# Statistics of two normalisations moved from VectorE to accumulated ScalarE passes

## The chip, the cores and the metric

One core of a Trainium2 chip runs the whole program. The metric is the device time of one execution in microseconds, median over runs; lower is better.

## What is computed

Two layers over 8 sequences of 1024 tokens with 128 channels (float32). Each layer normalises its input over the channels (first normalisation), sends it through a state-space block (a projection to 256 channels, a causal convolution over 4 tokens, a recurrence with 16 states per channel, a gate, an output projection) and through a mixture of experts, and adds the product of the two to its input. In layer 1 the gated output of the recurrence is normalised over its 256 channels as well (second normalisation), ahead of the output projection. Cut to what matters:

```python
def _layernorm(x, axis=-1, eps=1e-05):
    m = jnp.mean(x, axis=axis, keepdims=True)
    v = jnp.var(x, axis=axis, keepdims=True)
    return (x - m) / jnp.sqrt(v + eps)
...
        # layer 1's state-space block
        out = ssm_out * gate
        mu = jnp.mean(out, axis=-1, keepdims=True)
        var = jnp.mean(jnp.square(out - mu), axis=-1, keepdims=True)
        out = (out - mu) * lax.rsqrt(var + 1e-05) * ln_g + ln_b
        return out @ W_out.T
...
    xn = _layernorm(x, axis=-1)
    s = _L0_attn_ref(xn, ...)
    g = _silu(_L0_ffn_ref(xn, ...))
    x = x + s * g
    xn = _layernorm(x, axis=-1)
    s = _L1_attn_ref(xn, ...)
    g = _silu(_L1_ffn_ref(xn, ...))
    x = x + s * g
```

## The kernel before, in words

**Bodies and units.** The sequences of both layers are numbered 0 to 15 (0 to 7 are layer 0). The program is a pipeline of bodies numbered -1 to 16, each of 32 units k. In body g the recurrence runs for sequence g: a unit is one state n of one half c of the 256 channels (c, n = divmod(k, 16)). Beside it the same body does the front of sequence g + 1 (convolution, projections, step sizes), the back of sequence g - 1 (gate, output projection, residual) and the loading and first normalisation of sequence g + 2. Body -1 has only front work, body 16 only back work. Each engine walks the units in its own written order and waits on semaphores; the lists FRONT and BACK and the constants E_... and S_... say in which unit an engine issues a piece. Part of the bodies run in hardware loops of two bodies.

**The recurrence.** ScalarE makes the decay of unit k + 3 (`act_core`, L918). PE spreads the B row of unit k + 1 into PSUM (`pe_b`, L884) once scan k - 1 is done. VectorE multiplies it with u (`dve_inject`, L935) and scans (`dve_scan`, L943). POOL multiplies the scan's result with C (`pool_core`, L950), SP loads the C rows three units ahead (L871) behind POOL's product, PE adds the products up into y (`pe_y`, L902, two units behind). VectorE's side work of unit k lies between the injection and the scan of unit k + 1.

**Front and back.** At units 0 and 1 PE transposes the normalised tokens xn (L481), ScalarE takes them out (L584), PE makes the convolution in groups of four matmuls x00, x01, ... (L493), in layer 0 at units 1 and 2, each ahead of that unit's B matmul, in layer 1 at units 4 and 6. The step sizes end in a chain for each half of the channels: ScalarE's Exp and Ln (L623 to L626) at unit 22 (21 in layer 1) and 26, POOL's sum one unit later (L966), ScalarE's Exp (L618) and VectorE's L825 two units later, POOL's sum L969 three, VectorE's clip L828 (layer 1) four units later. x_tok and xn are also buffers of this chain. In layer 1 the experts' blocks run beside: PE's L376 to L390, ScalarE's L402 to L409, each block loaded by SP two units ahead, behind a wait of that unit's C row load; POOL gathers the experts' outputs in units 1 to 4 (L438). PE transposes the gated output back (L986, in units 3, 5, 8 and 10), ScalarE takes it out (L1057), PE projects (L996), VectorE scales with out_r (L1033).

**First normalisation** (`dve_norm`, L694; `act_norm`, L565): at unit 27 VectorE makes the statistics of the 8 token tiles with bn_stats (L698) and bn_aggr (L702), and adds epsilon (L705); at unit 28 ScalarE takes Ln and Exp of it (L569, L571), and VectorE makes -mean * rstd (L708); at unit 29 ScalarE normalises 8 tiles with Identity (L577). PE's transposes wait for all of xn.

**Second normalisation** (`dve_back`, L1013 to L1023): at unit 2 of the body after a layer-1 recurrence VectorE makes bn_stats (L1016) and bn_aggr (L1020) of the gated output and adds epsilon (L1023), ahead of its work on the gate's logits (L750), which frees the side bank that PE's first L986 needs; ScalarE makes Ln and Exp at unit 4 (L1060, L1062). The mean is folded into the projection's weights. `wait_apart` (L294) is a wait and a copy of one element (L298).

## Time and profile before

| | us |
|---|---|
| median of 3 runs | 2486.25 |
| lowest, highest | 2480.49, 2496.74 |
| the profiled execution | 2480.78 |
| its span in the profile | 2478.9 |

The mean granted TensorE clock was 0.868 of 2.4 GHz.

How to read the profile: it is one execution, with times in microseconds from the span's start. A row of the page's first part has an engine's busy time, its share of the span and its instructions. A row of the view by line has line, engine, operation, output and inputs with shapes and count, then busy time and the mean of one in ns, then the idle time of the engine just before and what ended it. A row of a time line has start, duration, engine, line, operation, count, and in brackets the idle time before and its releaser. A row of waits has who waited for whom, total, times and the longest. A row of windows has the stretch and its length, then for PE, PEld (weight loads), DVE (VectorE), ACT (ScalarE) and POOL the busy time and instructions, then the granted clock, the DMA share and GB/s.

### The profile page before, as it was taken

How to read it: one execution, taken by the hardware profiler on the slowest of the kernel's cores; microseconds unless marked ns; L12 is line 12 of the kernel's file. 1: busy time of each engine (PE TensorE's matmuls, PEld its weight loads, DVE VectorE, ACT ScalarE, POOL GpSimd, SP SyncE). 2: the span in 40 equal slices, each digit the busy share in tenths (PEclk: the TensorE clock that was granted, in tenths of full speed). 3: DMA queues.
4: the chain of work that ended last, by engine and by line, in shares of the span. 5: the costliest groups of instructions: out<-in, count | busy, mean ns of one | idle time of the engine just before them, and what ended most of it. 6: DMA issues, size and time to landing. Idle time of an engine off the chain costs nothing.

```text
span 2478.9 us, 33920 instructions
## 1 busy us (share of the span) xinstructions
PE 1983.5 (80%) x10936; PEld 1438.4 (58%) x10936; DVE 2249.2 (91%) x2395; ACT 1388.4 (56%) x2258; POOL 1567.6 (63%) x740
## 2 busy tenths in 40 slices
PE   6787868878787878868698896978979879698685
PEld 3455646555554656555466665656756666576574
DVE  3599999999999999999989989999899898988996
ACT  3555555646555555636457475574755746657452
POOL 0356656666666666667666676766667676666755
PEclk9897989989797989889699897998879989789787
DMA  1333434434333434433466665665556656556573
GB/s 42 110 133 118 149 121 142 138 114 146 128 137 119 145 121 143 138 126 134 152 201 196 195 202 188 195 202 190 194 174 198 210 177 199 179 191 209 180 239 119
DMA packets 189110, 396.16 MB, mean 160 GB/s; under 512 B 20800, under 2 KB 105088, under 8 KB 188928
## 3 DMA queue, kind: packets, MB, share of 16 engines
q1 hardware_dynamic: 182880, 384.63, 47.8%
q0 software_dynamic: 4096, 8.40, 1.1%
q8 instruction: 94, 1.54, 0.3%
q10 hardware_dynamic: 1952, 0.87, 0.1%
q14 instruction: 88, 0.72, 0.1%
HBM read 370.36 MB, written 23.46 MB: 159 GB/s over the span
## 4 chain that ended last, share of the span: by engine, by line
issue 30%; POOL 26%; PE 21%; DVE 17%; DMA 2%; ACT 2%; POOLq 1%; DVEq 0%; SPq 0%; ACTq 0%
POOL weighted L950 19%; DVE hs L943 6%; DVE b_ps L935 5%; PE y_ps L902 4%; PE side_ps L493 4%; PE b_ps L884 2%; POOL g_tok L438 2%; DMA block_x<-sorted_x 2%; POOL sp_t L966 2%; PE side_ps L380 1%; POOL sorted_x L433 1%; PE side_ps L390 1%; PE side_ps L546 1%; PE side_ps L500 1%; PE side_ps L525 1%
## 5 line engine op out<-in xcount | busy, mean ns | idle before, releaser
L950 POOL TENSOR_TENSOR weighted<-hs,c_sb 128x1024 f32<-128x1024 f32 x512 | 1222.0, 2389 | 780.9 <-DVE hs L943 771.2
L943 DVE TENSOR_TENSOR_SCAN hs<-decay,b_ps 128x1024 f32<-128x1024 f32 x512 | 1168.4, 2282 | 33.6 <-POOL weighted L950 13.7
L935 DVE TENSOR_TENSOR b_ps<-u,b_ps 128x1024 f32<-128x1024 f32 x512 | 619.7, 1210 | 102.2 <-PE b_ps L884 94.4
L918 ACT ACTIVATE decay<-dt,A 128x1024 f32<-128x1024 f32 x512 | 585.3, 1146 | 76.8 <-DVE hs L943 76.3
L902 PE MATMUL y_ps<-ident,weighted 128*128 128x128 f32 x4096 | 620.4, 302 | 7.2 <-POOL weighted L950 7.2
L902 PEld LDWEIGHTS y_ps<-ident,weighted 128*128 128x128 f32 x4096 | 553.7, 158 | 99.4 <-issue 33.9
L884 PE MATMUL b_ps<-parts,spread 96*128 96x512 bf16 x1024 | 344.5, 421 | 225.0 <-DVE hs L943 224.9
L884 PEld LDWEIGHTS b_ps<-parts,spread 96*128 96x128 bf16 x1024 | 88.6, 104 | 372.9 <-DVE hs L943 263.0
L493 PE MATMUL side_ps<-xnT,conv_mm 128*128 128x512 f32 x512 | 243.4, 620 | 1.6 <-ACT xl L588 0.8
L588 ACT ACTIVATE xl<-side_ps,conv_b 128x512 f32<-128x512 f32 x64 | 44.0, 688 | 211.7 <-PE side_ps L493 211.7
L493 PEld LDWEIGHTS side_ps<-xnT,conv_mm 128*128 128x128 f32 x512 | 96.9, 199 | 105.9 <-issue 100.6
L390 PE MATMUL side_ps<-block_xT,expert 128*128 128x128 f32 x960 | 141.2, 295 | 12.9 <-ACT block_y L404 12.9
L402 ACT ACTIVATE block_xT<-side_ps 128x128 f32<-128x128 f32 x120 | 33.0, 275 | 194.2 <-PE side_ps L382 136.1
L390 PEld LDWEIGHTS side_ps<-block_xT,expert 128*128 128x128 f32 x960 | 131.1, 212 | 17.0 <-ACT block_y L404 9.3
L376 PE MATMUL side_ps<-ident,block_x 128*128 128x128 f32 x120 | 38.0, 317 | 74.2 <-DMA block_x<-sorted_x 47.6
L409 ACT ACTIVATE values<-side_ps,expert 128x128 f32<-128x128 f32 x224 | 63.6, 366 | 54.0 <-PE side_ps L390 53.7
L409 ACT ACTIVATE keys<-side_ps,expert 128x128 f32<-128x128 f32 x256 | 72.2, 363 | 30.2 <-PE side_ps L390 29.3
L533 PE MATMUL side_ps<-proj_rows,dt_w 64*128 64x512 f32 x64 | 42.6, 750 | 55.0 <-DVE expert L689 55.0
L966 POOL TENSOR_TENSOR sp_t<-sp_t,x_tok 128x1024 f32<-128x1024 f32 x16 | 38.1, 2378 | 76.0 <-ACT sp_t L625 76.0
L380 PE MATMUL side_ps<-expert,keys 128*128 128x128 f32 x512 | 82.2, 314 | 3.0 <-ACT keys L409 3.0
L546 PE MATMUL side_ps<-keys,xnT 128*128 128x512 f32 x128 | 79.1, 703 | 5.4 <-ACT dt L613 3.1
L561 PEld LDWEIGHTS side_ps<-values,expert 128*128 128x128 f32 x512 | 73.2, 206 | 15.0 <-issue 4.2
(168 smaller groups left out, 2745.4 us busy)
## 6 DMA issues: line engine op xcount, KB each, us to landing
c_sb<-c_rows SPq DMA_DIRECT2D x512, 512.0 KB, 3.8
expert<-in_experts SPq DMA_DIRECT2D x120, 578.0 KB, 4.7
block_x<-sorted_x SPq DMA_DIRECT2D x120, 64.0 KB, 3.5
sorted_y<-block_y SPq DMA_DIRECT2D x120, 64.0 KB, 3.6
x_tok<-in_x SPq DMA_DIRECT2D x8, 512.0 KB, 4.5
x_back<-in_x SPq DMA_DIRECT2D x8, 512.0 KB, 5.8
x<-x_back SPq DMA_DIRECT2D x8, 512.0 KB, 3.4
x_tok<-x SPq DMA_DIRECT2D x8, 512.0 KB, 5.6
```

What stands on the lines that cost most here:

```text
L380: pe.matmul(bank[:, 0:DM], hidden[n % 2][:, m * P:(m + 1) * P], expert[n % 2][:, FF + m * DM:FF + (m + 1) * DM], start=(m == 0), stop=False)
L390: mm = pe.matmul(bank[:, m * P:(m + 1) * P], expert[i % 2][:, m * P:(m + 1) * P], block_xT[i % 2][:, :], start=True, stop=True)
L409: a = act.activation(hidden[i % 2][:, m * P:(m + 1) * P], bank[:, m * P:(m + 1) * P], ACT.Relu, bias=expert[i % 2][:, 2 * FF + m:2 * FF + ...
L493: mm = pe.matmul(bank[:, :], conv_mm[layer][:, c, tap, :], xnT[:, col:col + HALF], start=(tap == 0), stop=(tap == TAPS - 1))
L546: pe.matmul(bank[:, :], xnT[:, TAPS + j * P:TAPS + (j + 1) * P], keys[:, :], start=True, stop=True).then_inc(done, 1)
L884: mm = pe.matmul(b_ps[kb % 2][:, cols], spread[:, n, :], parts[side][:, cols], start=True, stop=True)
L902: mm = pe.matmul(y_ps[:, cols], weighted[kr % 4][:, cols], ident[:, :], is_transpose=True, start=(layer == 1 and n == 0 and j % 4 == 0), s ...
L918: act.activation(decay[ka % 4][:, :], dt[p if own else 1 - p][:, c, :], ACT.Exp, scale=A[layer][:, c, n:n + 1]).then_inc(decay_ready, 1)
L935: dve.tensor_tensor(b_ps[k % 2][:, :], u[:, c, :], b_ps[k % 2][:, :], ALU.mult).then_inc(inject_ready, 1)
L943: dve.tensor_tensor_scan(hs[k % 2][:, :], decay[k % 4][:, :], b_ps[k % 2][:, :], 0.0, ALU.mult, ALU.add)\
L950: pool.tensor_tensor(weighted[k % 4][:, :], hs[k % 2][:, :], c_sb[k % 4][:, :], ALU.mult)\
L966: pool.tensor_tensor(sp_t, sp_t, sp_a[c], ALU.add).then_inc(shifted, 1)
```

## The change

The statistics leave VectorE. At unit 27 ScalarE makes minus the mean of each of 8 tiles as the accumulated sum of a Copy scaled by -1/128; at unit 28 the sum of squares of the differences with eight Square passes, then Ln (with epsilon as its bias and 1/128 as scale) and Exp; POOL multiplies minus the mean with rstd at unit 29 (`pool_norm`, behind that unit's product and L969); ScalarE normalises four tiles at unit 30 and four at unit 31; PE's second transposes wait for the second four. For the second normalisation ScalarE makes four Copy passes over 256 channels in each of units 3 and 4, four Square passes in each of units 5 and 6, and Ln and Exp at unit 7. The passes write their values to a bfloat16 scratch tile. L698 to L708 and L1013 to L1023 of VectorE go. For sequence 0 the passes run ahead of body -1. A few semaphores and constants follow.

```diff
...
@@ -440,7 +441,7 @@
-        E_LOAD, E_STATS, E_RSTD, E_NORM = 25, 27, 28, 29
+        E_LOAD, E_MEAN, E_RSTD, E_SHIFT, E_NORM = 25, 27, 28, 29, (30, 31)
         S_GATE, S_SILU_X = (6, 2), (12, 12)
         S_SILU_Z, S_MUL, S_ADD = (12, 19), 21, (9, 22)
         S_REST, S_SP, S_U = (24, 23), ((22, 26), (21, 26)), (26, 25)
@@ -474,8 +475,7 @@
         def pe_front(pe, B, layer, s, g, q, k):
             for name in at(layer, k, ("tr0", "tr1")):
                 n = int(name[2])
-                if n == 0:
-                    pe.wait_ge(xn_ready, g + 1)
+                pe.wait_ge(xn_ready, 2 * g + 1 + n)
                 bank, done = fill(pe, B, name)
                 for j in range(4):
                     mm = pe.transpose(bank[:, j * P:(j + 1) * P], xn[:, 4 * n + j, :], ident[:, :])
@@ -563,19 +563,36 @@
                 mm.then_inc(done, 1)
         def act_norm(act, layer, s, g, k):
+            if k == E_MEAN:
+                act.wait_ge(x_in, 16 * (g + 1))
+                for j in range(TILES):
+                    i = act.activation(scrap[:, j * DM:(j + 1) * DM], x_tok[:, j, :], ACT.Copy, scale=-1.0 / DM, accum_out=minus_mean[:, j:j + 1])
+                i.then_inc(mean_ready, 1)
             if k == E_RSTD:
-
-                act.wait_ge(ln_step, 3 * g + 2)
-                act.activation(rstd[:, :], rstd[:, :], ACT.Ln).then_inc(rstd_ready, 1)
+                act.wait_ge(mean_ready, g + 1)
+                for j in range(TILES):
+                    i = act.activation(scrap[:, j * DM:(j + 1) * DM], x_tok[:, j, :], ACT.Square, bias=minus_mean[:, j:j + 1],
+                                       accum_out=squares[:, j:j + 1])
+                i.then_inc(squares_ready, 1)
+                act.wait_ge(squares_ready, g + 1)
+                act.activation(rstd[:, :], squares[:, :], ACT.Ln, bias=eps[:, 0:1], scale=1.0 / DM).then_inc(rstd_ready, 1)
                 act.wait_ge(rstd_ready, 2 * g + 1)
                 act.activation(rstd[:, :], rstd[:, :], ACT.Exp, scale=-0.5).then_inc(rstd_ready, 1)
-            if k == E_NORM:
-                act.wait_ge(ln_step, 3 * g + 3)
-                if layer == 1:
-                    at_least(act, scattered, 16 * TILES * s)
-                for j in range(TILES):
+            if k in E_NORM:
+                n = E_NORM.index(k)
+                if n == 0:
+                    act.wait_ge(nmr_ready, g + 1)
+                    if layer == 1:
+                        at_least(act, scattered, 16 * TILES * s)
+                for j in range(4 * n, 4 * n + 4):
                     i = act.activation(xn[:, j, :], x_tok[:, j, :], ACT.Identity, bias=nmr[:, j:j + 1], scale=rstd[:, j:j + 1])
                 i.then_inc(xn_ready, 1)
+
+        def pool_norm(pool, g, k):
+            if k == E_SHIFT:
+                pool.wait_ge(rstd_ready, 2 * g + 2)
+                at_least(pool, xn_ready, 2 * g)
+                pool.tensor_tensor(nmr[:, :], minus_mean[:, :], rstd[:, :], ALU.mult).then_inc(nmr_ready, 1)
         def act_front(act, B, layer, s, g, q, k):
             for name in at(layer, k, ("tr0", "tr1")):
@@ -691,22 +708,6 @@
                                          share[:, j, :].unsqueeze(2).to_broadcast([P, E0, EH]),
                                          ALU.max, ALU.mult).then_inc(done, 1)
-        def dve_norm(dve, g, k):
-            if k == E_STATS:
-                dve.wait_ge(x_in, 16 * (g + 1))
-                for j in range(TILES):
-                    i = dve.bn_stats(stats[:, j, :], x_tok[:, j, :])
-                i.then_inc(ln_step, 1)
-                wait_apart(dve, ln_step, 3 * g + 1)
-                for j in range(TILES):
-                    i = dve.bn_aggr(mv[:, j, :], stats[:, j, :])
-                i.then_inc(ln_extra, 1)
-                dve.wait_ge(ln_extra, g + 1)
-                dve.tensor_scalar(rstd[:, :], mv[:, :, 1], EPS, None, ALU.add).then_inc(ln_step, 1)
-            if k == E_RSTD:
-                dve.wait_ge(rstd_ready, 2 * g + 2)
-                dve.scalar_tensor_tensor(nmr[:, :], mv[:, :, 0], -1.0, rstd[:, :], ALU.mult, ALU.mult).then_inc(ln_step, 1)
-
         def dve_front(dve, B, layer, s, g, q, k):
             if layer == 0 and k == gate_step(B, 0):
                 n = 9 * s
...
@@ -1010,17 +1010,6 @@
                 bank, done = take(dve, B, f"out{n}")
                 dve.tensor_tensor(sum_tok[:, tiles, :], bank[:, :].rearrange("p (j d) -> p j d", d=DM),
                                   g_tok[p][:, tiles, :], ALU.mult).then_inc(done, 1)
-            if layer == 1 and k == 2:
-                dve.wait_ge(y_taken, 2 * g + 2)
-                for j in range(TILES):
-                    i = dve.bn_stats(out_stats[:, j, :], zs[p][:, j, :])
-                i.then_inc(back_sum, 1)
-                wait_apart(dve, back_sum, s + 1)
-                for j in range(TILES):
-                    i = dve.bn_aggr(out_mv[:, j, :], out_stats[:, j, :])
-                i.then_inc(back_step1, 1)
-                dve.wait_ge(back_step1, 3 * s + 1)
-                dve.tensor_scalar(out_r[:, :], out_mv[:, :, 1], EPS, None, ALU.add).then_inc(back_step1, 1)
             for name in at(f, k, ("out0", "out1")) if layer == 1 else []:
                 n = int(name[3])
                 if n == 0:
...
@@ -1055,9 +1044,25 @@
                 c, t = divmod(int(name[2]), 2)
                 bank, done = take(act, B, name)
                 act.activation(dt[p][:, c, t * HALF:(t + 1) * HALF], bank[:, :], ACT.Copy).then_inc(done, 1)
-            if layer == 1 and k == 4:
-                act.wait_ge(back_step1, 3 * s + 2)
-                act.activation(out_r[:, :], out_r[:, :], ACT.Ln).then_inc(back_act, 1)
+            if layer == 1 and k in (3, 4):
+                if k == 3:
+                    act.wait_ge(y_taken, 2 * g + 2)
+                else:
+                    act.wait_ge(out_mean_ready, 2 * s + 1)
+                for j in range(4 * (k - 3), 4 * (k - 3) + 4):
+                    i = act.activation(scrap[:, j % 4 * CH * P:(j % 4 + 1) * CH * P], zs[p][:, j, :], ACT.Copy, scale=-1.0 / (CH * P), accum_out=out_mean[:, j:j + 1])
+                i.then_inc(out_mean_ready, 1)
+            if layer == 1 and k in (5, 6):
+                if k == 5:
+                    act.wait_ge(out_mean_ready, 2 * s + 2)
+                else:
+                    act.wait_ge(out_squares_ready, 2 * s + 1)
+                for j in range(4 * (k - 5), 4 * (k - 5) + 4):
+                    i = act.activation(scrap[:, j % 4 * CH * P:(j % 4 + 1) * CH * P], zs[p][:, j, :], ACT.Square, bias=out_mean[:, j:j + 1], accum_out=out_squares[:, j:j + 1])
+                i.then_inc(out_squares_ready, 1)
+            if layer == 1 and k == 7:
+                act.wait_ge(out_squares_ready, 2 * s + 2)
+                act.activation(out_r[:, :], out_squares[:, :], ACT.Ln, bias=eps[:, 0:1], scale=1.0 / (CH * P)).then_inc(back_act, 1)
                 act.wait_ge(back_act, 2 * s + 1)
                 act.activation(out_r[:, :], out_r[:, :], ACT.Exp, scale=-0.5).then_inc(back_act, 1)
@@ -1203,7 +1208,8 @@
                 act.wait_ge(prep_act, 4)
                 act.activation(small[:, 2, 0:NS], small[:, 3, 0:NS], ACT.Ln).then_inc(prep_act, 1)
-            for k in (E_RSTD, E_NORM):
+            act.wait_ge(prep, 1)
+            for k in (E_MEAN, E_RSTD) + E_NORM:
                 act_norm(act, 0, 0, 0, k)
             def body(g, like):
...
@@ -1302,8 +1309,6 @@
             dve.wait_ge(prep_pe, 1)
             weights_of(0)
             assert step[0] == PREP_CONV
-            for k in (E_STATS, E_RSTD):
-                dve_norm(dve, 0, k)
             def body(g, like):
                 for k in range(UNITS):
@@ -1328,8 +1333,6 @@
                     dve_front(dve, (g, like), layer, s, g + 1, (like + 1) % 2, k)
                     if layer == 0:
                         dve_score(dve, (g, like), s, k)
-                if like + 2 < 2 * SEQS:
-                    dve_norm(dve, g + 2, k)
                 if like == -1:
                     dve_prepare(dve, k)
@@ -1337,6 +1340,8 @@
         @block.gpsimd
         def _(pool):
+            pool_norm(pool, 0, E_SHIFT)
+
             def body(g, like):
                 for k in range(UNITS):
                     front = g + 1 - SEQS if layer_at(like + 1) == 1 else None
...
```

## Rows read from the trace of the kernel before

**Rows 1.** The page: busy time, share of the span and instructions.

```profile
PE 1983.5 (80%) x10936; PEld 1438.4 (58%) x10936; DVE 2249.2 (91%) x2395; ACT 1388.4 (56%) x2258; POOL 1567.6 (63%) x740
```

**Rows 2.** Groups by line of VectorE, whole span.

```profile
L943 DVE TENSOR_TENSOR_SCAN hs<-decay,b_ps 128x1024 f32<-128x1024 f32 x512 | 1168.4, 2282 | 33.6 <-POOL weighted L950 13.7
...
L935 DVE TENSOR_TENSOR b_ps<-u,b_ps 128x1024 f32<-128x1024 f32 x512 | 619.7, 1210 | 102.2 <-PE b_ps L884 94.4 <-ACT decay L918 4.9 <-issue 1.0
...
L698 DVE BATCH_NORM_STATS2 stats<-x_tok 128x6 f32<-128x128 f32 x128 | 26.1, 277 | 0.0
...
L1016 DVE BATCH_NORM_STATS2 out_stats<-zs 128x6 f32<-128x256 f32 x64 | 21.6, 411 | 0.0
...
L705 DVE TENSOR_SCALAR rstd<-mv 128x8 f32<-128x8 f32 x16 | 19.0, 1186 | 0.5
...
L702 DVE BATCH_NORM_AGGREGATE mv<-stats 128x2 f32<-128x6 f32 x128 | 10.1, 151 | 0.0
```

**Rows 3.** Waits of VectorE from 240 to 1100 us: total, times, longest.

```profile
DVE b_ps L935 <- PE b_ps L884: 10.9, 15, 1.9
```

**Rows 4.** Groups by line of ScalarE, whole span.

```profile
L918 ACT ACTIVATE decay<-dt,A 128x1024 f32<-128x1024 f32 x512 | 585.3, 1146 | 76.8 <-DVE hs L943 76.3
...
L402 ACT ACTIVATE block_xT<-side_ps 128x128 f32<-128x128 f32 x120 | 33.0, 275 | 194.2 <-PE side_ps L382 136.1 <-PE side_ps L376 58.0
...
L569 ACT ACTIVATE rstd<-rstd 128x8 f32<-128x8 f32 x16 | 3.1, 196 | 6.5 <-DVE rstd L705 6.5
```

**Rows 5.** Time line of a layer-0 body from unit 27 on.

```profile
643.60 2.35 POOL L966 TENSOR_TENSOR sp_t<-sp_t,xn 128x1024 f32<-128x1024 f32 x1
...
644.65 1.33 DVE L705 TENSOR_SCALAR rstd<-mv 128x8 f32<-128x8 f32 x1
...
645.99 1.06 ACT L618 ACTIVATE xn<-sp_t 128x1024 f32<-128x1024 f32 x1 [4.51 <-POOL sp_t L966]
...
648.40 2.35 POOL L950 TENSOR_TENSOR weighted<-hs,c_sb 128x1024 f32<-128x1024 f32 x1 [2.44 <-DVE hs L943]
...
649.21 2.62 DVE L825 SCALAR_TENSOR_TENSOR sum_tok<-sum_tok,xn 128x1024 f32<-128x1024 f32 x1
...
651.94 3.18 ACT L577 ACTIVATE xn<-x_tok,nmr,rstd 128x128 f32<-128x128 f32 x8 [3.36 <-DVE nmr L708]
...
656.51 2.36 POOL L969 TENSOR_TENSOR dt<-dt,sum_tok 128x1024 f32<-128x1024 f32 x1
```

**Rows 6.** Time line of PE, the same stretch and the next body's start.

```profile
660.21 1.34 PE L481 MATMUL side_ps<-ident,xn 128*128 128x128 f32 x8
...
662.69 3.60 PE L493 MATMUL side_ps<-xnT,conv_mm 128*128 128x512 f32 x8
```

**Rows 7.** Window of one microsecond there; granted clock stands behind POOL.

```profile
660.00:661.00 1.00, 1.00 (x7) 1.00 (x7) 1.00 (x2) 0.00 (x0) 1.00 (x1) 0.59 0.00 0
```

**Rows 8.** Time lines of a layer-1 body, units 2 to 6.

```profile
1545.91 2.70 DVE L1016 BATCH_NORM_STATS2 out_stats<-zs 128x6 f32<-128x256 f32 x8
...
1550.22 0.66 PE L986 MATMUL side_ps<-ident,zs 128*128 128x128 f32 x4 [1.73 <-DVE probs L750]
...
1553.64 2.35 POOL L950 TENSOR_TENSOR weighted<-hs,c_sb 128x1024 f32<-128x1024 f32 x1 [1.24 <-DVE hs L943]
...
1561.90 0.33 PE L376 MATMUL side_ps<-ident,block_x 128*128 128x128 f32 x1 [1.15 <-DMA block_x<-sorted_x]
...
1567.71 1.23 DVE L935 TENSOR_TENSOR b_ps<-u,b_ps 128x1024 f32<-128x1024 f32 x1 [2.38 <-PE b_ps L884]
```

**Rows 9.** Time lines of ScalarE and PE at the start and the end.

```profile
95.47 3.19 ACT L577 ACTIVATE xn<-x_tok,nmr,rstd 128x128 f32<-128x128 f32 x8 [1.90 <-DVE nmr L708]
...
102.31 6.44 PE L493 MATMUL side_ps<-xnT,conv_mm 128*128 128x512 f32 x8 [0.78 <-ACT xnT L584]
...
2456.40 0.60 ACT L1057 ACTIVATE dt<-side_ps 128x512 f32<-128x512 f32 x1 [12.95 <-PE side_ps L986]
```

More of the change, by code:

```diff
@@ L112, in build @@
         g_tok = [sb(f"g_tok{q}", [P, TILES, DM]) for q in range(2)]
-        stats = sb("stats", [P, TILES, 6])
-        mv = sb("mv", [P, TILES, 2])
+        scrap = sb("scrap", [P, LEN], BF16)
+        eps = sb("eps", [P, 1])
+        minus_mean = sb("minus_mean", [P, TILES])
+        squares = sb("squares", [P, TILES])
         rstd = sb("rstd", [P, TILES])
@@ L168, in build @@
         shift_col = hs[0][:, P:P + CH * P].rearrange("p (c d) -> p c d", c=CH)
[L169 to L170 removed]
+        out_mean = sb("out_mean", [P, TILES])
+        out_squares = sb("out_squares", [P, TILES])
         out_r = sb("out_r", [P, TILES])
@@ L1354, in body @@
                         pool_front(pool, layer, g + 1, (like + 1) % 2, k)
+                    if like + 2 < 2 * SEQS:
+                        pool_norm(pool, g + 2, k)
                     pool_indirect(pool, front, back, (like + 1) % 2, k)
             over_bodies(pool, body)
-PREP_TAPS = 1 + CH
+PREP_TAPS = 2 + CH
 PREP_CONV = PREP_TAPS + 5 + CH
```

11 lines of the change are left out of this document (4 added, 7 removed).

## The prediction

> **What bounds the kernel now.** I read the busy shares first: VectorE is busy 91% of the span, ScalarE 56% [rows 1]. Then the groups by line of VectorE, for what the change takes from it: in them L935 waits 94.4 us in all for the B matmul of L884 [rows 2]. Then the waits by window: in the stretch 240 to 1100 us, which is layer 0, it is only 10.9 us in 15 waits [rows 3]. So VectorE sets the pace in layer 0, and PE is just behind it at certain steps; in layer 1 PE, POOL and DMA take turns with it. Last I followed the time lines around the statistics, since a share of busy time doesn't say what is late next.
>
> **What is removed.** The four largest groups are 26.1 (L698), 21.6 (L1016), 19.0 (L705) and 10.1 us (L702) [rows 2]: 76.8 us; the small ones (L1020, L708, L1023, three of the copies of L298) have about 5 us or less each, some 16 more. By busy time alone 93 us, 3.7%, would go. Per sequence this is 3.6 us in unit 27 and 4.1 us in unit 2 of a layer-1 sequence.
>
> **What is added.** ScalarE gets 16 passes over 128x128 per sequence and layer and, in layer 1, 16 over 128x256. No row shows a pass with an accumulator. Nearest rows: eight Identity passes with two pointer operands take 3.18 us, 0.40 each [rows 5]; a 128x128 copy out of PSUM lasts 275 ns, a 128x8 Ln 196 ns, a 128x1024 Exp 1146 ns [rows 4]. If the accumulator needs a small instruction of its own, the upper end is 0.40 + 0.20 = 0.60; the lower end is half of that, 0.20, if the plain pass overlaps its neighbour as the copies may. I take 0.40 for the mean and 0.50 for the squares (it has one pointer operand), as the Identity row is nearest, and 0.1 more for 256 columns: 3.2 and 4.0 us for eight, 2.0 and 2.4 us for four wide ones. In all 16 x 7.2 + 8 x 8.8 = 186 us on ScalarE, which then is busy 64%. It must be paid only where ScalarE is late. POOL's shift over 128x8 is in no row: at least 0.1, at most 1 us, taken as 0.25.
>
> The Trainium skill, "ScalarE: Activation LUTs", section What ACT_TABLE_LOAD costs, gives an ACTIVATE 186 ns plus 0.833 ns an element, 93 ns for each pointer operand, with 93 ns of overlap. By it the plain passes would be 0.20 and 0.29 us, without the accumulator's read; its 387 ns for Identity agrees with the row's 398. By that, 105 us would be added rather than 186.
>
> **Layer 0, unit 27 on (7 bodies).** I take the body around 640 us. Scan 28 starts 3.6 us earlier and ends at about 644.6. POOL's L966 still ends at 645.95 and ScalarE's L618 at 647.05 [rows 5], as both hang on scan 27. The eight mean passes fit ahead of L618: ScalarE waits there for POOL. L825 needs L618's output and POOL's SBUF port: before, it lasted 2.62 us and ended 1.1 us after the product of L950 beside it (648.40 + 2.35). Now that product starts when L966 ends and is over at 648.3, so L825 ends at 649.4 and scan 29 starts there, not at 651.83 (649.21 + 2.62): 2.4 of the 3.6 us are left. The squares run from 647.3 to 651.3, Ln and Exp to 651.9, one decay to 653.0. Unit 31 wants it behind scan 29, an injection and scan 30, at 649.4 + 2.28 + 1.21 + 2.28 = 655.2 [rows 2]: hidden. The new wait is POOL's. Its shift stands behind the product of unit 29 and L969, which before started at 656.51 and now starts at 654.1 and ends at 656.45; the shift is done at 656.7. The Identity passes, before from 651.94 to 655.12, now run from 656.8 to 658.4 and, behind one decay of 1.1, from 659.5 to 661.1. PE's second four transposes start at 661.1; they take half of 1.34 to 1.91 us; with the B matmul and y matmuls behind them (1.14 us before, from 661.55 to 662.69, twice that at half clock) the first convolution group L493, before at 662.69 [rows 6], starts between 663.0 and 664.4. ScalarE evacuates the first transposes only behind the second half and a further decay, before 663, which doesn't decide. So PE is 0.3 to 1.7 us late, though VectorE came 2.4 us early. What is late next is PE: the waits of [rows 3] in layer 0 are nearly all at units 2 to 5 behind this group, about two a body. PE has no slack there, so all of the gain is lost and a lateness of about 1.2 us is added: 7 x 1.2 = +8 us. Bounds: -2 a body (-14), if the port or the halves fall better, and +4 (+28), below.
>
> The Trainium skill, "SBUF — State Buffer", section SBUF: two separate sides, says that a VectorE instruction with two SBUF inputs and POOL lock one port pair for a whole instruction. The trace agrees: L705 over 8 columns took 1.33 us at 644.65 [rows 5] while L966 ran until 645.95. By this rule some 1.1 us of each unit 27 is port wait, which counts in the 3.6.
>
> **Layer 1, unit 27 on (7 bodies).** The same chain shortens scan 29 by 2.4, but the PE transposes come late there anyway (they stand behind a block load that the program issues in unit 31, behind the product of unit 30). That product starts about 2 us earlier, behind the shift. ScalarE's squares delay the Relu passes of the last block but one, and with them the B matmul of unit 31 by about 2 us, hidden behind POOL's product and the port wait of L828. I take 1.9: 7 x 1.9 = -13 us (bounds 0 and -25).
>
> **Layer 1, unit 2 on.** L1016 and what follows it take 4.1 us from 1545.91. PE's transposes L986 waited 1.73 us behind them for a bank [rows 8]. But POOL is full: its gathers run in units 1 to 4, and its product at 1553.64 waited only 1.24 us for the scan. With the scan 4.1 us earlier it starts 1.2 us earlier. SP issues the next block load behind this product, PE waits 1.15 us for it at 1561.90, and VectorE waits 2.38 us for PE at 1567.71 [rows 8]. So the gain is 1.2 us: 7 x 1.2 = -8 us (bounds +10 and -29). ScalarE's four passes a step (2.0 or 2.4 us) lie in its waits for PE; yT and Relu evacuations come at most 0.5 us late.
>
> **Start and end.** Nothing covers the passes there. In the second sequence's normalisation 7.2 us of passes and two decays (2.2) now go ahead of the Identity passes at 95.47, whose wait of 1.90 us goes: 7.5 us at most. The convolution at 102.31 had some slack [rows 9]; I take +5. The first sequence adds 1. At the end, ScalarE evacuates yT in four pieces from 2456.40 [rows 9]; 8 x 0.5 and 8 x 0.6 us now stand between these, 8.8 us, part of it beside PE's transposes, which ScalarE waited for: +6.
>
> **Sum.** +8 - 13 - 8 + 6 + 6 = -1 us, on the profiled execution's 2480.78 (span 2478.9). The median shown is 2486.25, 5.5 us above it, so I forecast 2485 us.
>
> **Rivals.**
> A, VectorE's time comes back. For it: 91% busy, and 10.9 us of waits in 860 us of layer 0. Against it: the same waits stand just behind the stretch that shortens. If the 2.4 us stay in layer 0 and layer 1 keeps 2.4 and 2.0 us, it is 7 x (-2.4 - 2.4 - 2.0) + 12 = -36: 2450 us. With everything back, 2393. Chance 0.19.
> B, slower: PE's clock in layer 0. PE gets a gap of 1.7 us between the two halves of its transposes. In this body the granted clock was 0.59 in the microsecond from 660, so 1.2 GHz nearly to its end [rows 7], and the convolution behind it took 3.60 us for eight matmuls; at the start, after idle time, the same eight took 6.44 us [rows 6, 9]. If the clock doesn't rise before L493, each body loses 2.8 us more: 7 x 2.8 = +20, and with the start too and upper values for the passes (start and end +6) it is 2511. It decides if L493's first group is above 5 us in most layer-0 bodies. Chance 0.24.
> C, the accumulator read is dear: above 0.7 us a pass the squares push the decay of unit 31 late and the means delay L618. At 1.0 us each of 15 bodies loses 3 us and start and end 8 more: 2540. Chance 0.04.
> My forecast: 0.53.
>
> **Numbers.** A measurement of this kernel can tell about 1%, 25 us. Faster by over 1% is most of A and a rest of mine: 0.19. Slower by over 1% is half of B, C and a rest: 0.20. Within 1%: 0.61. The range is 2454 to 2514: A's 2450 lies just outside, B's 2511 inside.
>
> **What would show it.** Right: VectorE's busy time falls by some 90 us and its waits for L884 grow by nearly as much; the first L493 of a layer-0 body starts 22 to 23.5 us after scan 27's end; Identity passes in two halves of 1.6 us with a wait for POOL; eight means in 3.2, eight squares in 4.0 us; layer-0 bodies 1 us longer, layer-1 bodies 3 us shorter; last yT evacuation 6 us later against the last scan. Wrong: layer-0 bodies shorter than before, a pass above 0.7 us, or ScalarE's passes named in PE's waits in units 3 to 6 of layer 1.

## The result, and the profile after

The changed kernel took 2453.55 us in the median, the kernel before 2490.98 us beside it: a ratio of 0.988, 95% interval 0.985 to 0.991. It is faster by 1.2% (0.9 to 1.5%), half a microsecond below the range's lower end of 2454 and beyond the 1% that I held likeliest to contain it. The profiled spans are 2478.9 and 2451.1 us, 28 us apart.

These rows of the changed kernel stand against [rows 1], [rows 2] and, for ScalarE, [rows 4]. L574 holds the Square passes, L569 the Copy passes.

```profile
PE 1976.7 (81%) x10936; PEld 1427.6 (58%) x10936; DVE 2167.9 (88%) x1948; ACT 1532.6 (63%) x3026; POOL 1570.7 (64%) x756
...
L935 DVE TENSOR_TENSOR b_ps<-u,b_ps 128x1024 f32<-128x1024 f32 x512 | 620.5, 1212 | 123.0 <-PE b_ps L884 115.4
```

```profile
L574 ACT ACTIVATE scrap<-x_tok,minus_mean 128x128 bf16<-128x128 f32 x128 | 49.3, 387 | 0.0
L569 ACT ACTIVATE scrap<-x_tok 128x128 bf16<-128x128 f32 x128 | 37.5, 297 | 4.2 <-DMA x_tok<-x 4.1
...
L569 ACT ACTIVATION_READ_ACCUMULATOR scrap<-x_tok 128x1 f32 x128 | 24.2, 189 | 0.0
L574 ACT ACTIVATION_READ_ACCUMULATOR scrap<-x_tok,minus_mean 128x1 f32 x128 | 24.0, 188 | 0.0
```

VectorE's busy time fell by 81 us and the time came down by 28; ScalarE's rose by 144 us. Each pass is two instructions, an ACTIVATE and a read of the accumulator, 0.49 and 0.58 us by their sum, but they overlap their neighbours (0.29 and 0.39 us from start to start).

The waits of the changed kernel over the whole span (total, times, longest), then those of layer 0 alone (240 to 1100 us), against [rows 3].

```profile
DVE b_ps L935 <- PE b_ps L884: 115.4, 109, 5.7
PE side_ps L381 <- ACT keys L410: 34.8, 7, 6.7
ACT xn L588 <- POOL nmr L595: 34.3, 15, 3.7
DVE sum_tok L826 <- ACT xn L635: 26.1, 16, 6.5
```

```profile
DVE b_ps L935 <- PE b_ps L884: 28.2, 29, 1.9
...
DVE sum_tok L826 <- ACT xn L635: 7.9, 6, 1.3
```

In layer 0 VectorE's waits for the B matmul went from 10.9 us in 15 to 28.2 us in 29, and a new wait of 1.3 us a body came ahead of L826. The time line of the layer-0 body of [rows 5, 6] shows both, and the new chain between them:

```profile
643.03 1.06 ACT L635 ACTIVATE xn<-sp_t 128x1024 f32<-128x1024 f32 x1 [2.20 <-POOL sp_t L966]
644.18 2.19 DVE L826 SCALAR_TENSOR_TENSOR sum_tok<-sum_tok,xn 128x1024 f32<-128x1024 f32 x1 [1.31 <-ACT xn L635]
...
647.68 0.21 ACT L580 ACTIVATE rstd<-rstd 128x8 f32<-128x8 f32 x1
650.97 2.36 POOL L969 TENSOR_TENSOR dt<-dt,sum_tok 128x1024 f32<-128x1024 f32 x1
653.26 0.22 POOL L595 TENSOR_TENSOR nmr<-minus_mean,rstd 128x8 f32<-128x8 f32 x1
653.52 1.65 ACT L588 ACTIVATE xn<-x_tok,nmr,rstd 128x128 f32<-128x128 f32 x4 [3.55 <-POOL nmr L595]
657.88 1.11 PE L481 MATMUL side_ps<-ident,xn 128*128 128x128 f32 x4 [1.53 <-ACT xn L588]
659.95 1.23 DVE L935 TENSOR_TENSOR b_ps<-u,b_ps 128x1024 f32<-128x1024 f32 x1 [0.91 <-PE b_ps L884]
661.28 3.60 PE L493 MATMUL side_ps<-xnT,conv_mm 128*128 128x512 f32 x8
```

rstd, the reciprocal standard deviation, is there at 647.9, POOL's shift only at 653.5, since it stands behind L950 and L969 in POOL's queue; Identity and PE's transposes follow it.

For all runs I took the start of each of the 512 scans L943 (L942, L944 or L954 where a kernel's lines are shifted) from the trace and averaged the distance from one unit's scan to another's. "First" and "third" are the starts of body 0's scans 0 and 2, "tail" is the end of the trace less the start of the last scan; all in us.

```
                 27-28  28-29  29-30  30-31    0-4    2-3     first   third   tail
 bodies          0-13   0-13   0-13   8-13   1,2,4-6  9-14
before           6.97   5.88   3.50   6.31   15.36   8.72   101.05  110.63  31.73
changed          3.51   6.84   3.50   6.47   18.67   7.50    97.47  108.90  36.34
e1_first_only    3.51   6.84   3.50   6.47   18.68   8.50    97.71  109.26  33.63
e2_second_only   6.97   5.87   3.50   6.31   15.67   7.52    96.49  105.08  36.24
e3_shift_vector  3.51   6.84   4.66   5.19   15.33   7.43    95.83  107.27  36.34
e4_double_first  3.51   6.84   3.50   8.97   18.43   7.63   109.26  121.45  38.07
e5_shift_stt     3.51   6.84   4.66   5.19   15.11   7.39    97.71  109.25  36.34
e6_relu_first    3.51   6.84   4.67   5.19   15.18   7.39    97.11  109.23  36.26
e7_tail_spread   3.51   6.84   4.66   5.19   15.42   7.44    97.35  109.50  31.83
e8_one_step      3.51   6.84   3.50   6.46   18.69   7.38    97.39  109.10  37.98
e9_shift_early   3.51   6.84   3.50   6.31   14.91   7.56    97.36  109.67  36.35
e10_shift_mid    3.51   6.84   3.50   6.47   15.56   7.53    97.48  108.92  37.78
e11_early_tail   3.51   6.84   3.50   6.31   15.56   7.69    97.75  109.31  33.69
e12_no_add       5.60   5.86   3.50   6.31   15.32   8.52    98.81  107.35  31.94
```

Read the first two lines. In layer 0 a body wins 3.46 us from unit 27 to 28, gives 0.96 back from 28 to 29 and 3.31 from 0 to 4: 0.8 us worse in bodies 1, 2, 4, 5 and 6. In layer 1, where the step 30-31 gives another 0.16 back, 2.2 to 2.4 of the 3.46 us stay; units 0 and 1 give back less than in layer 0 (5.6 us in bodies 7 to 15 together, 3.1 of it in body 8). From unit 2 to 3 another 1.2 us go, the mean of bodies 9 to 14. By bodies: 0 to 6, the seven of layer 0, come to +0.9 us together, bodies 7 to 14 to -28.8, body 15 to -1.0, the start to -3.6, the tail to +4.6.

### The profile page after: what moved, and what is told of

Its sections match the earlier page's. It is cut to its first block, busy times and chain, and to the rows that moved or that the text cites. A ratio compares the mean times of both kernels' runs of the same rounds, so it can differ in the third digit from the quotient of the medians.

```text
span 2451.1 us, 34250 instructions
## 1 busy us (share of the span) xinstructions
PE 1976.7 (81%) x10936; PEld 1427.6 (58%) x10936; DVE 2167.9 (88%) x1948; ACT 1532.6 (63%) x3026; POOL 1570.7 (64%) x756
## 4 chain that ended last, share of the span: by engine, by line
issue 32%; POOL 28%; PE 22%; DVE 10%; ACT 3%; DMA 3%; POOLq 1%; SPq 0%; ACTq 0%; DVEq 0%
POOL weighted L950 21%; PE y_ps L902 5%; PE side_ps L493 4%; DVE b_ps L935 3%; DVE hs L943 3%; PE b_ps L884 3%; DMA block_x<-sorted_x 3%; POOL sorted_x L434 2%; PE side_ps L381 2%; PE side_ps L391 1%; POOL g_tok L439 1%; POOL sp_t L966 1%; POOL dt L969 1%; PE side_ps L500 1%; PE side_ps L538 1%
## 5 line engine op out<-in xcount | busy, mean ns | idle before, releaser
L950 POOL TENSOR_TENSOR weighted<-hs,c_sb 128x1024 f32<-128x1024 f32 x512 | 1222.7, 2391 | 745.9 <-DVE hs L943 733.7
L943 DVE TENSOR_TENSOR_SCAN hs<-decay,b_ps 128x1024 f32<-128x1024 f32 x512 | 1168.7, 2283 | 37.5 <-POOL weighted L950 16.5
L884 PE MATMUL b_ps<-parts,spread 96*128 96x512 bf16 x1024 | 348.8, 426 | 176.5 <-DVE hs L943 173.6
L884 PEld LDWEIGHTS b_ps<-parts,spread 96*128 96x128 bf16 x1024 | 90.1, 105 | 325.1 <-DVE hs L943 214.9
L493 PE MATMUL side_ps<-xnT,conv_mm 128*128 128x512 f32 x512 | 242.6, 618 | 0.8 <-ACT xl L605 0.8
L493 PEld LDWEIGHTS side_ps<-xnT,conv_mm 128*128 128x128 f32 x512 | 97.4, 200 | 104.0 <-issue 100.2
L381 PE MATMUL side_ps<-expert,keys 128*128 128x128 f32 x512 | 73.6, 291 | 34.8 <-ACT keys L410 34.8
L381 PEld LDWEIGHTS side_ps<-expert,keys 128*128 128x128 f32 x512 | 68.0, 206 | 36.5 <-ACT keys L410 36.5
L546 PE MATMUL side_ps<-keys,xnT 128*128 128x512 f32 x128 | 84.1, 744 | 4.9 <-ACT dt L630 2.6
```

What stands on the lines that cost most here:

```text
L381: pe.matmul(bank[:, 0:DM], hidden[n % 2][:, m * P:(m + 1) * P], expert[n % 2][:, FF + m * DM:FF + (m + 1) * DM], start=(m == 0), stop=False)
L493: mm = pe.matmul(bank[:, :], conv_mm[layer][:, c, tap, :], xnT[:, col:col + HALF], start=(tap == 0), stop=(tap == TAPS - 1))
L546: pe.matmul(bank[:, :], xnT[:, TAPS + j * P:TAPS + (j + 1) * P], keys[:, :], start=True, stop=True).then_inc(done, 1)
L884: mm = pe.matmul(b_ps[kb % 2][:, cols], spread[:, n, :], parts[side][:, cols], start=True, stop=True)
L943: dve.tensor_tensor_scan(hs[k % 2][:, :], decay[k % 4][:, :], b_ps[k % 2][:, :], 0.0, ALU.mult, ALU.add)\
L950: pool.tensor_tensor(weighted[k % 4][:, :], hs[k % 2][:, :], c_sb[k % 4][:, :], ALU.mult)\
```

## The experiments

Ratios are to the kernel before, measured on the same chip.

**e1 and e2: one normalisation each.** e1 takes `dve_back`, the Ln/Exp of `act_back` and their tiles from the kernel before; e2 takes `dve_norm`, `act_norm` and the one-step Identity from it.

```diff
 e1:
+            if layer == 1 and k == 2:
...
-            if layer == 1 and k in (3, 4):
...
 e2:
+                    dve_norm(dve, g + 2, k)
-                        pool_norm(pool, g + 2, k)
```

> Only the first normalisation's statistics go to ScalarE (with the shift on POOL and the two-step normalising); the second normalisation stays on VectorE as before. Theory (the gain is the sum of places on VectorE's path: about 3.4 us at unit 28 and 1.0 given back at unit 29 in each of seven layer-1 bodies, about 1 us more in layer 0, 3.6 us less at the start): -3.6 + 0.9 - 17 = -20 us, ratio to the kernel before 0.992, and no tail penalty. Rival (the two parts work only together, or layer 1 gains by the second normalisation's part): no more than -8 us, ratio 0.997 or above.

> Only the second normalisation's statistics go to ScalarE; the first stays on VectorE as before. Theory: unit 2 of seven layer-1 bodies loses 1.3 us of VectorE, -9 us, the tail after the last scan grows by 4.6 us: sum -4 to -7 us, ratio 0.997 to 0.998, layer 0 and the start unchanged. Rival (this part brought most of the layer-1 gain): -15 us or more, ratio under 0.994.

Measured: e1 0.9955 (0.9938 to 0.9972), -11 us; e2 0.9946 (0.9925 to 0.9966), -13 us. The sum, -25 us, is the -30 of both within the intervals, so the parts do not need each other. But my split was off: e1 brought half of what I expected, e2 two to three times as much, near its rival's bound. The table shows where each belongs: e1 has all of the change's columns but 2-3 (8.50 against 7.50) and the tail, e2 has only 2-3 and the tail. e1 gives back all that unit 28 wins in layer 0.

The columns 2-3 and tail give e2 only some -4 us. Its start came 4.6 us earlier, which its edit doesn't touch. Most of the rest stands at a step that the table doesn't have: from unit 15 to 16, bodies 9 to 14 are 9.0 us shorter in e2 than before, and 11.6 us in the changed kernel. There VectorE waits for PE's B matmul (4.25 us at 1766.34 before), and PE's granted clock differs. The same matmuls of PE, in body 11 of the kernel before:

```profile
1756.33 0.30 PE L376 MATMUL side_ps<-ident,block_x 128*128 128x128 f32 x1 [1.95 <-ACT keys L409]
...
1760.86 1.92 PE L902 MATMUL y_ps<-ident,weighted 128*128 128x128 f32 x8
...
1765.61 0.60 PE L884 MATMUL b_ps<-parts,spread 96*128 96x512 bf16 x2
```

and in body 12 of the changed kernel:

```profile
1900.65 0.30 PE L377 MATMUL side_ps<-ident,block_x 128*128 128x128 f32 x1 [1.95 <-ACT keys L410]
...
1903.16 1.04 PE L902 MATMUL y_ps<-ident,weighted 128*128 128x128 f32 x8
...
1906.71 0.60 PE L884 MATMUL b_ps<-parts,spread 96*128 96x512 bf16 x2
```

From the first row to the last it is 9.3 us at a granted clock of 0.66 (1756 to 1766), and 6.1 us at 1.00 (1901 to 1907). Over all 14 kernels the step from unit 15 to 16 took 7.9 us or more in 15 of 18 cases (bodies 9 to 14) where VectorE makes the second statistics (before, e1, e12), and in 13 of 66 where ScalarE makes them. So by these profiles, one a kernel, this gain goes with the second normalisation. Why the clock is up there more often, no run shows.

**e3 and e5: the shift on VectorE.** The theory of the forecast was that layer 0 loses its gain because PE gets xn late. So I moved the 128x8 product off POOL.

```diff
-                pool.tensor_tensor(nmr[:, :], minus_mean[:, :], rstd[:, :], ALU.mult)
+                dve.tensor_tensor(nmr[:, :], minus_mean[:, :], rstd[:, :], ALU.mult)
```

In each the call moves to VectorE's side work of unit 29. e5 is e3 with the other form of the same product.

```diff
-                dve.tensor_tensor(nmr[:, :], minus_mean[:, :], rstd[:, :], ALU.mult)
+                dve.scalar_tensor_tensor(nmr[:, :], minus_mean[:, :], 1.0, rstd[:, :], ALU.mult, ALU.mult)
```

> The changed kernel with one edit: the product mean x rstd (128x8) is made by VectorE in its side work of unit 29 and not by POOL. Theory (in layer 0 what unit 28 wins is lost in units 1 to 4, as Identity waits for POOL's shift, which stands behind the product for u of 2.4 us, and PE's transposes and convolution come later by that): Identity begins some 3 us earlier, the seven layer-0 bodies get up to 2.4 us shorter each, -10 to -17 us against the changed kernel, ratio to the kernel before 0.981 to 0.984. Rival 1 (PE's own row of work from unit 30 to unit 3 is the bound, not its input): within 3 us of the changed kernel, 0.988. Rival 2 (VectorE now waits for ScalarE's Exp at unit 29): slower than the changed kernel, 0.990 or above.

> The changed kernel with the shift on VectorE, as in the run before, but written as a scalar_tensor_tensor (mean x 1.0 x rstd) and not as a tensor_tensor. In the run before the tensor_tensor of 128x8 took 1265 ns on average on VectorE and ended with POOL's L950, while the kernel before's scalar_tensor_tensor L708 of the same size took 259 ns. Theory (that form is not held by POOL's running pass, and VectorE is the bound at unit 30): the 1.1 us at unit 30 goes in 14 bodies, -12 to -15 us against the run before, ratio to the kernel before 0.975 to 0.978. Rival (both engines meet on something else and this form waits as long): 1.2 us again and ratio 0.980 to 0.984.

Measured: e3 0.982 (0.979 to 0.986), e5 0.983 (0.981 to 0.985). The theory stood: the distance from unit 0 to 4 in layer 0 is back at 15.3 us, as before. A price came with it, which the time line of e3 shows:

```profile
643.15 2.36 POOL L950 TENSOR_TENSOR weighted<-hs,c_sb 128x1024 f32<-128x1024 f32 x1 [3.36 <-DVE hs L943]
644.11 1.42 DVE L595 TENSOR_TENSOR nmr<-minus_mean,rstd 128x8 f32<-128x8 f32 x1
645.45 2.27 DVE L943 TENSOR_TENSOR_SCAN hs<-decay,b_ps 128x1024 f32<-128x1024 f32 x1
645.57 1.65 ACT L588 ACTIVATE xn<-x_tok,nmr,rstd 128x128 f32<-128x128 f32 x4 [1.10 <-DVE nmr L595]
```

A product over 8 columns took 1.42 us and ended with POOL's pass (643.15 + 2.36 = 645.51). I thought the other form was free of this, as L708 had been short before. It was not: in e5 its durations (shortest, median, longest) are

```profile
L595 DVE SCALAR_TENSOR_TENSOR nmr<-minus_mean,rstd x16: 166/1420/1427, 15.5 to 2135.7; 128x8 f32<-128x8 f32 x16
```

so the theory of e5 fell: the form doesn't matter here. Before, L708 started right behind L825 and beside no pass of POOL (0.15 us at 651.76, with POOL idle until 654.18). The Trainium skill, "SBUF — State Buffer", section SBUF: two separate sides, has a rule that fits: a VectorE instruction with two SBUF inputs and a POOL instruction hold the shared port pair in turn for a whole instruction; both forms have two, and the 1420 ns, ending with POOL's pass, agree.

**e4: the first normalisation's passes twice.**

```diff
+                for j in range(TILES):
+                    i = act.activation(scrap[:, j * DM:(j + 1) * DM], x_tok[:, j, :], ACT.Copy, scale=-1.0 / DM, accum_out=spare[:, j:j + 1])
+                i.then_inc(again, 1)
+                act.wait_ge(again, 2 * g + 1)
```

and the same ahead of the squares.

> The changed kernel with each pass of the first normalisation made twice (the first copy's sum goes to a spare tile): 128 Copy and 128 Square passes more, 90 us more of ScalarE. Theory (ScalarE's passes cost only where their result or what is queued behind them is waited for: the start, the sum for x at unit 29, Relu of the block in layer 1): start +5.5, unit 29 of 13 bodies 0 to +3 each, +10 to +40 us against the changed kernel, ratio 0.992 to 1.004. Rival (ScalarE has slack for them everywhere): within 6 us of the changed kernel, ratio 0.988 to 0.990.

Measured: 0.999 (0.997 to 1.001), +27 us against the changed kernel for 89 us more of ScalarE. The theory's size held; its places only in part. The first scan is 11.8 us later, where I had 5.5 (two sequences of passes stand ahead of it and not one), layer 0 hardly moves (18.43), unit 29 not at all, but from unit 30 to 31 layer 1 goes from 6.47 to 8.97, 2.5 us a body: the wait for Relu.

```profile
1531.36 1.12 ACT L412 ACTIVATE keys<-side_ps,expert 128x128 f32<-128x128 f32 x4
...
1532.62 2.05 PE L383 MATMUL side_ps<-expert,keys 128*128 128x128 f32 x8 [9.86 <-ACT keys L412]
1535.33 1.03 PE L895 MATMUL b_ps<-parts,spread 96*128 96x512 bf16 x2
1536.49 1.23 DVE L946 TENSOR_TENSOR b_ps<-u,b_ps 128x1024 f32<-128x1024 f32 x1 [4.94 <-PE b_ps L895]
```

**e6: that Relu ahead of the squares**, on top of e5.

```diff
-                    if layer_at(like) == 1:
+                    if layer_at(like) == 1 and k != E_RSTD + 1:
                         act_blocks(act, (g, like), g - SEQS, k)
+                    if layer_at(like) == 1 and k == E_RSTD:
+                        act_blocks(act, (g, like), g - SEQS, k + 1)
                     act_norm(act, layer, s, g + 2, k)
```

> e5_shift_stt with ScalarE's Relu of the last block of layer 1 (which stands in unit 29, behind the squares of unit 28) ahead of the squares. Theory (PE's product for the block waits 5 to 7 us for this Relu in each of seven bodies, and VectorE then waits 1.7 us at unit 31 for PE's B): unit 31 of seven layer-1 bodies loses up to 1.7 us, -5 to -12 us against e5, layer 0 unchanged; ratio 0.970 to 0.976. Rival (VectorE waits at unit 31 for PE's row of work as such, which it did in the kernel before too): within 3 us of e5.

Measured: 0.983 (0.981 to 0.985), as e5, and the step 30-31 stays at 5.19. PE's wait did shrink, from 36.6 us in e5 to

```profile
PE side_ps L381 <- ACT keys L410: 12.4, 7, 2.0
```

so this wait, which had grown from 15.6 us (before, L376) to 34.8 in the changed kernel, cost nothing in e6. In the changed kernel itself VectorE waits for PE at unit 31, but its L829 behind it is then short, as POOL's pass is half over (rows of the changed kernel):

```profile
1519.65 1.23 DVE L935 TENSOR_TENSOR b_ps<-u,b_ps 128x1024 f32<-128x1024 f32 x1 [1.72 <-PE b_ps L884]
1520.79 1.40 DVE L829 TENSOR_SCALAR dt<-dt 128x1024 f32<-128x1024 f32 x1
```

and the kernel before had no wait there, but an L828 of 2.84 us. The sums (1.72 + 1.40 and 2.84) differ by 0.3 us.

**e7: the tail.** The last body's passes stand at units 3, 5, 8 and 10, one group behind each evacuation.

```diff
+        TAIL = (3, 5, 8, 10, 11)
...
+            m0, m1, q0, q1, r0 = (3, 4, 5, 6, 7) if layer_at(B[1]) is not None else TAIL
```

> e5_shift_stt with the last body's passes of the second normalisation spread between the four evacuations of yT (means after the first and second, squares after the third and fourth). Theory (behind the last scan ScalarE's 16 passes of 0.40 and 0.49 us stand ahead of the second and third evacuation, and PE waits for these): the stretch behind the last scan falls from 36.3 to about 32 us, -4 us against e5, all else unchanged. Rival (that stretch is bound by the gather of g_tok or by PE's clock): no change of it.

Measured: 36.34 to 31.83 us, as expected; 0.2% is too small for the ratio (0.983, 0.980 to 0.986). The tail has a scatter of its own: with unchanged tail code it was 31.73 to 33.63 us in three kernels (before, e12, e1) and 36.24 to 38.07 in nine. The last evacuations and VectorE's first L1022, in the changed kernel and in e7:

```profile
2432.91 0.58 ACT L1046 ACTIVATE dt<-side_ps 128x512 f32<-128x512 f32 x1
...
2434.76 0.60 ACT L1046 ACTIVATE dt<-side_ps 128x512 f32<-128x512 f32 x1 [1.27 <-PE side_ps L986]
...
2439.29 1.12 DVE L1022 SCALAR_TENSOR_TENSOR sum_tok<-side_ps,out_r,bias_out 128x128 f32<-128x128 f32 x4 [16.54 <-PE side_ps L996]
```

```profile
2430.41 0.58 ACT L1048 ACTIVATE dt<-side_ps 128x512 f32<-128x512 f32 x1
...
2434.62 1.13 DVE L1022 SCALAR_TENSOR_TENSOR sum_tok<-side_ps,out_r,bias_out 128x128 f32<-128x128 f32 x4 [12.02 <-PE side_ps L996]
```

**e8: eight Identity passes in one step**, on the changed kernel (`E_NORM = (30,)`, PE waits once).

> The changed kernel (shift on POOL) with the eight Identity passes in one go at unit 30 instead of four at unit 30 and four at unit 31. Theory (in layer 0 PE waits for the second half, which ends at 657.8 in the body shown, and would have it at 656.8): 0.5 to 1 us less in each layer-0 body, -3 to -7 us against the changed kernel, ratio 0.985 to 0.987. Rival (two steps are needed so that scan 1's decay is made in time): VectorE waits for decay L918, 0 to +1 us a body, ratio 0.988 to 0.993.

Measured: 0.988 (0.986 to 0.990), as the changed kernel; 0-4 is 18.69. The ratio is at the edge of the rival's, but nothing moved. The theory had left out PE: in halves, its first four transposes run beside the second half of the passes; in one go, all eight stand behind them. L493 starts 7.6 us behind the start of Identity in e8 (653.84 and 661.40), 7.8 in the changed kernel.

**e9, e10, e11: the shift earlier on POOL.** e3 showed that the place matters and that VectorE costs 1.16 us a body at unit 29, so the shift stays on POOL but moves up its queue: ahead of L950 of unit 29 (e9, e11) or between L950 and L969 (e10). e11 has e7's tail too.

```diff
                 for k in range(UNITS):
                     pool_waits(pool, front, back, k)
+                    if like + 2 < 2 * SEQS:
+                        pool_norm(pool, g + 2, k)
                     if 0 <= like < 2 * SEQS:
                         pool_core(pool, g, k)
...
-                    if like + 2 < 2 * SEQS:
-                        pool_norm(pool, g + 2, k)
 act_norm:
                     act.wait_ge(nmr_ready, g + 1)
+                    at_least(act, log_ready, CH * g)
```

> The changed kernel with POOL's shift of unit 29 ahead of POOL's own L950 of that unit and not behind L950 and L969 (ScalarE's Identity then waits for VectorE's L826 of unit 28 itself, as it reuses that tile). Theory (layer 0 loses its gain only because Identity comes late, and VectorE's own shift cost 1.1 us a body as it stood behind POOL's pass): the shift lands about 648.0 in the body shown and not 653.3, Identity starts at 650, units 1 to 4 of layer 0 lose nothing and unit 30 adds nothing: layer-0 bodies 2.5 us shorter than in the changed kernel, layer-1 bodies the same; -14 to -20 us against the changed kernel, ratio to the kernel before 0.980 to 0.982. With VectorE's 1.1 us gone in layer 1 too it should be 5 to 15 us faster than the two kernels with the shift on VectorE (0.983), ratio down to 0.977. Rival (POOL, held by the wait for ScalarE's Exp, starts L950 late, and scan 31 waits for it): 0.985 to 0.990.

> The same with the shift between POOL's L950 and L969 of unit 29. Theory: the shift lands about 651.2, 2.1 us earlier than in the changed kernel and 3 us later than in e9; PE's transposes come 2 us earlier, so most of the loss in units 1 to 4 of layer 0 goes: -10 to -16 us against the changed kernel, ratio 0.981 to 0.984. Rival (the loss needs the whole lead of e9): 0.986 to 0.988.

> e9_shift_early with the passes of the last body spread between the evacuations of yT as in e7. Theory: e9 less 4.5 us behind the last scan, ratio 0.975 to 0.980. Rival (the two meet): as e9.

Measured: e9 0.979 (0.975 to 0.984), e10 0.980 (0.976 to 0.984), e11 0.979 (0.974 to 0.984). The seven layer-0 bodies together are 16.2 us shorter than before in e9 and 15.1 in e10, against +0.9 in the changed kernel. All three are faster than the changed kernel beyond the intervals; among themselves, and from e3 and e5, the ratios don't tell them apart. The time line of e9:

```profile
641.79 0.21 ACT L580 ACTIVATE rstd<-rstd 128x8 f32<-128x8 f32 x1
641.91 2.18 ACT L919 ACTIVATE decay<-dt,A 128x1024 f32<-128x1024 f32 x2
642.08 0.20 POOL L596 TENSOR_TENSOR nmr<-minus_mean,rstd 128x8 f32<-128x8 f32 x1 [2.67 <-ACT rstd L580]
...
642.76 2.36 POOL L951 TENSOR_TENSOR weighted<-hs,c_sb 128x1024 f32<-128x1024 f32 x1 [0.48 <-DVE hs L944]
...
643.99 1.64 ACT L589 ACTIVATE xn<-x_tok,nmr,rstd 128x128 f32<-128x128 f32 x4
```

POOL had been idle ahead of L950 anyway (3.36 us in e3 above), so the shift is free there, and Identity starts 2.0 us behind rstd and not 5.6. One part of e9's theory fell: it isn't clearly faster than e3 in layer 1 (1213.7 and 1218.9 us for bodies 7 to 14). The table says why: e3's 1.16 us at 29-30 comes back as 1.1 at 30-31 (5.19 against 6.31). So it was a loss in layer 0 only, 7 x 1.16 = 8 us. e11's tail was 33.69 us, 2.7 less than e9's, where 4.5 was expected, within the tail's scatter; its ratio doesn't tell it from e9.

**e12: the kernel before without L705.** Ln takes epsilon as bias and reads the variance itself; nothing else moves.

```diff
-                act.activation(rstd[:, :], rstd[:, :], ACT.Ln).then_inc(rstd_ready, 1)
+                act.activation(rstd[:, :], mv[:, :, 1], ACT.Ln, bias=eps[:, 0:1]).then_inc(rstd_ready, 1)
-                i.then_inc(ln_extra, 1)
-                dve.wait_ge(ln_extra, g + 1)
-                dve.tensor_scalar(rstd[:, :], mv[:, :, 1], EPS, None, ALU.add).then_inc(ln_step, 1)
+                i.then_inc(ln_step, 1)
```

> The kernel before with one instruction less: VectorE's L705 (variance + epsilon, 128x8) goes, and ScalarE's Ln takes epsilon as its bias and reads the variance itself, as in the changed kernel; both statistics stay on VectorE. L705 took 1327 ns (median of 16), and in the body shown it ended with POOL's L966 (645.98 and 645.96). Theory (of the 3.5 us that unit 28 lost in each body, 1.2 us is this small instruction standing behind POOL's pass, which needs nothing moved to ScalarE; and as Identity and PE's work come earlier by the same, layer 0 keeps it): unit 28 loses 1.2 us in 14 bodies, -12 to -17 us, ratio 0.993 to 0.995. Rival 1 (the next small instruction, L708, or L825 meets POOL's pass instead, or layer 0 gives it back): 0 to -5 us, ratio 0.998 or above. Rival 2 (the statistics' 16 small instructions are what the move was worth): within 2 us.

Measured: 0.996 (0.994 to 0.998), -10 us, between the theory and rival 1. The step 27-28 fell by 1.37 us of the change's 3.46, and layer 0 kept it (15.32; its seven bodies are 10.6 us shorter than before). So two fifths of what unit 28 won can be had by dropping one instruction over eight columns, with every pass left on VectorE; in the body of [rows 5] it ended with POOL's pass (645.98 and 645.95). In layer 1 the one profile shows no gain against before (1241.9 and 1244.1), where single bodies differ from before by -5.8 to +4.6 us, so a gain of 10 us could hide there.

## Where the prediction was right and where wrong

The mechanism of layer 0 was right, and so was the place: by my list, the first L493 of the body should start 22 to 23.5 us after scan 27's end; it started at 661.28, and scan 27 ended at 638.24 (635.96 + 2.28), 23.0. Identity came in two halves of 1.65 us behind a wait for POOL. VectorE's busy time fell by 81 us, but its wait for L884 grew by 21 and not by nearly as much as I had listed; 23 us more went to waits of L826 for ScalarE (3.0 before, 26.1 after). The sum had no term for the second largest gain of layer 1, at unit 15, and its terms for start and tail were too large. In steps:

- **Layer 0, +8 forecast, +0.9 measured.** Five of the seven bodies gave +0.5 to +1.3 each, 4.7 together against the 6 that 1.2 a body makes. Body 3, behind the turn of the hardware loop, gave -3.15: there PE's transposes were not waiting for xn but for issue, before and after (first row before, second changed), and VectorE's lead was passed on. That the one explains the other is not tested. I had one price for seven bodies. Body 0 gave -0.5.

```profile
520.02 1.96 PE L481 MATMUL side_ps<-ident,xn 128*128 128x128 f32 x8 [2.30 <-issue]
```

```profile
516.96 2.12 PE L481 MATMUL side_ps<-ident,xn 128*128 128x128 f32 x8 [1.98 <-issue]
```

- **Layer 1, unit 27 on, -13 forecast.** The step 28-29 gave 0.96 of 3.46 back and 30-31 0.16: 2.2 to 2.4 in bodies 8 to 13, 4.6 in body 7, -18.7 in all. I had 1.9 a body. Units 0 and 1 gave 5.6 back, for which I had no term; the two together are -13. The hiding of the late Relu behind POOL's pass and L828 was right (e6).
- **Layer 1, unit 2 on, -8 forecast.** In bodies 9 to 14 it is 1.2 a body, as forecast, in e2 and in the changed kernel; in body 15 it is 3.5. Together -10.8.
- **Unit 15 of layer 1, nothing forecast.** -11.6 us in bodies 9 to 14, by the higher granted clock shown at e2.
- **Bodies 7 to 15 came to -29.8.** The terms above make -35.5, and 5.7 came back elsewhere. Part of that is chance, in both directions: in the profiled execution of before a group of L493 in body 14 took 5.50 us (granted clock of that window, 2186 to 2193: 0.72), where it took 3.70 in the changed kernel (-3.5). The changed kernel has two such groups, of 5.40 us in body 9 and 6.20 in body 12, and the step from unit 6 to 7 is 2.4 and 4.1 us longer there. Such groups fall in other bodies from run to run.

```profile
2186.32 5.50 PE L493 MATMUL side_ps<-xnT,conv_mm 128*128 128x512 f32 x8
```

```profile
2156.28 3.70 PE L493 MATMUL side_ps<-xnT,conv_mm 128*128 128x512 f32 x8
```

- **Start, +6 forecast, -3.6 measured at the first scan, -1.7 at the third.** The largest miss, with the wrong sign, and in part a chance of the profile I had worked from. Three kernels have the old start (e12 but for L705): their third scan began at 110.63 (before), 105.08 (e2) and 107.35 us (e12), the changed kernel's at 108.90. Against the mean of the three the passes cost 1.2 us here and not 6. Of the 4.8 between, 2.6 goes back to the first sequence: I had added 1, but PE's first convolution came 1.6 us earlier (19.89 against 21.53; 21.52 in e2). Most of the rest is the size of the passes, 5.4 us a sequence and not 7.2. The second sequence's convolution runs at 97.75 in e2, and at 102.05 in the changed kernel.

```profile
97.75 5.46 PE L495 MATMUL side_ps<-xnT,conv_mm 128*128 128x512 f32 x8 [0.77 <-ACT xnT L586]
```

- **Tail, +6 forecast, +4.6 measured.** The size of the passes. Eight means start to start took 2.34 us and eight squares 3.1, 0.29 and 0.385 each, where I had 0.40 and 0.50; over 256 columns 0.40 and 0.49 against 0.50 and 0.60. That also makes ScalarE's +186 us into +144. My nearest row had two pointer operands and no accumulator; I took it whole and did not weigh it against the lower end. By my estimate from the figures of the Trainium skill's "ScalarE: Activation LUTs", section What ACT_TABLE_LOAD costs, the plain passes would be 0.20 and 0.29 us (and the total 108 us, where I had written 105). The trace is 0.09 above each; that this is what the read leaves uncovered is an inference.

So the sum of -1 us missed by 27: about 10 at the start, 7 in layer 0, 9 in layer 1 and 1.4 in the tail. About 3 of the start's 10 (110.63 against the mean of 107.7) and the 3.5 of body 14 lie in one execution of the kernel before; the slow groups of the changed kernel's own execution weigh the other way. The measured ratio isn't made of these two executions alone: it says -23 to -37 us.

One reading of the prediction doesn't hold as it stands. The rule on the shared port was told for an instruction with two SBUF inputs, and L705, named as the case that agrees, has one (the variance). That L705 lasted 1.33 us and ended with POOL's L966 is measured, and e12 shows what it cost; by which rule is not shown.

Rival A (VectorE's time comes back, 2450 us) came nearest in time, by a mixture and only half by its mechanism: layer 1 kept its 2.4 us at unit 27, layer 0 kept nothing, and the clock at unit 15 isn't in it. Rival B fell: the first L493 of bodies 1 to 6 took 3.60 us in each (granted clock 0.98 from 661 to 665). Rival C fell, as no pass took over 0.5 us from start to start.

Open: why PE's clock at unit 15 of layer 1 is higher once the second statistics have left VectorE, and why body 3 kept its gain in layer 0.
